# One normalisation and one gate of a fused conditioning kernel moved ahead of the hidden layer's work on VectorE and ScalarE

## The chip, the cores and the metric

The kernel runs on one core of a Trainium2 chip. The metric is the device time of one execution in microseconds, and the median over the runs is what counts. The engines are TensorE (PE in the profile; its weight loads are listed as PEld), VectorE (DVE), ScalarE (ACT), GpSimd (POOL) and SyncE (SP, which here only issues transfers). Each engine works through its own list of instructions in order, and the lists are tied together by semaphores.

## The reference

The input x is 8 x 1024 tokens of 512 features. Cut to what matters:

```python
h = ln(ln(x, pw_g[pathway], pw_b[pathway]), cp_g[kind], cp_b[kind])   # two norms, gathered rows
t = ln(x, tm_g[kind], tm_b[kind]);  s = ln(x, ms_g[scale], ms_b[scale])
m, n, r = x + mlp_ln(memory), x + mlp_ln(noise), x + mlp_ln(resource) # one row per batch
cat = [w0*h, w1*t, w2*m, w3*n, w4*r, w5*s]                            # w = softmax(aw)
x = x + ln(silu(cat @ int_W1 + int_b1) @ int_W2 + int_b2, int_g, int_be)
x = x + clip((x * style) @ weight.T * dcoef + bias, -256, 256)        # modulated linear layer
```

All in float32. The output has the shape of x.

## The kernel before

The 8192 tokens are cut into 16 groups of 512 (`GROUPS`, `GROUP`), and each group into 4 tiles of 128 tokens (`TPG`). Features lie on the partitions in 4 chunks of 128 (`C`), so nearly every product is a 128x128 weight block by 128x512 activations. To hold float32 accuracy each operand is split in a high part and a low remainder, and each product is three matmuls: high by high, low by high, high by low. ScalarE writes the high parts (`split_...`, and the second instruction of `hidden`), VectorE the low parts (`low_...`).

All lists are written out by hand, one turn of `for i in range(1, GROUPS)` on each engine. In turn i TensorE does the products of t and s (`unit_t`, `unit_s`), the transposes of h (`turn_h`), the products of h (`unit_h`), then for the group before it the modulated layer (`unit_y(i - 1, o)`, L1223 to L1226), then the products of x (`unit_x(i, o)`, L1190 to L1192), the transposes of the next group's statistics (`rows_in(n)`, L1123), and the second layer (`unit_u(i, o)`, L1210 to L1213) with three small products between (`gain("t", n, o)`, L1131), each of which multiplies the selected table rows of the next group. Here n is i + 1, and f is 4n, the number of the next group's first tile.

Between `unit_x` and `unit_u` lies the hidden layer. `hidden(i, o)` on ScalarE waits for `pre_ready` of chunk o, which `unit_x(i, o)` gives, applies Silu (L502) and copies the high part to `hi_c` (L504). `low_hid(i, o)` on VectorE (L802) forms the low part `lo_c`. `unit_u(i, 0)` takes them chunk by chunk:

```python
for c in range(C):
    pe.wait_ge(hid_hi, i * C + c + 1)
    ...                                     # two matmuls with hi["c"]
    pe.wait_ge(hid_lo, i * C + c + 1)
    last = ...                              # one matmul with lo["c"]
```

`gain("t", n, 0)` behind it waits for `rows_ready`, the end of three steps: `pick_rows(n)` on VectorE (L756), `split_rows(n)` on ScalarE (L497), `low_rows(n)` on VectorE (L762).

The h branch of the next group is prepared a tile at a time, on VectorE, GpSimd and ScalarE. For tile t: `x_moment` and `expand_stat`; `first_norm(t)` (L734 to L745) works on the table rows that `gather_gb` fetched; `rstd_a(t)` on GpSimd (L387) takes the reciprocal root `ra`; `second_norm(t)` on VectorE (L750) waits for the rows that `gather_gc(t)` (L375) fetched, and increments `q_done`; `gate(t)` on ScalarE (L474) waits for `q_done` and for `a_rstd`, and multiplies by `ra`. `gather_gc(t + 1)` writes the one buffer `gc`, and so waits for `second_norm(t)`. `finish(i - 1, o)` (L864, L866) clips a chunk of the group before and adds it to the output; it waits for `y_out(i - 1, o)` on ScalarE (L539), and that for `unit_y`.

Of the kernel before, what the change touches and what calls it, by code (L numbers as in the profile page):

```python
# [19 lines left out]
TPG = GROUP // P  # L20
# [29 lines left out]
def build(nc, x, x_turned, sel, idx_pw, idx_k, pw_table, cp_table, mlp_x, mem_w1, noi_res_w1, mlp_w2, mlp_rows, row_src,  # L50
          tab_src, int_w1, int_w2, cols_in, b2_row, aw, weight_t, affine_t, eye, sel_cmp, out):
    with ExitStack() as ctx:
# [153 lines left out]
        def y_place(i, o):  # L206
            return tmp["b"][:, o, :] if i == GROUPS - 2 else ug[:, o, :]
# [26 lines left out]
        def gb_tile(t):  # L234
            return gb_stage if t == 3 else gb[:, gb_slot(t) % GBUF]
# [223 lines left out]
        def _(act):  # L459
# [11 lines left out]
            def gate(t):  # L471
                act.wait_ge(q_done, t + 1)
                act.wait_ge(a_rstd, t + 1)
                nc.scalar.activation(gb_tile(t)[:, 1, :], gb_tile(t)[:, 0, :], ACT.Copy, scale=ra[:, t % 2, :]).then_inc(gate_done, 1)  # L474

            def split_t(i, c):
                act.wait_ge(t_raw, i * C + c + 1)
                nc.scalar.activation(hi["a"][:, c, :], tmp["a"][:, c, :], ACT.Copy).then_inc(t_hi, 1)  # L478

            def split_s(i, c):  # L480
                act.wait_ge(s_raw, i * C + c + 1)
                nc.scalar.activation(hi["b"][:, c, :], tmp["b"][:, c, :], ACT.Copy).then_inc(s_hi, 1)  # L482

            def split_h(i, j):
                bank = filled(act, "h", i, j)
                after(act, u_ready, i * C)
                nc.scalar.activation(hi["c"][:, :, j * P:(j + 1) * P], bank.rearrange("p (c t) -> p c t", c=C), ACT.Copy).then_inc(h_hi, 1)  # L487
# [18 lines left out]
            def u_out(i, o):  # L506
                act.wait_ge(u_ready, i * C + o + 1)
                if o < 3:
                    after(act, root_ready, i)
                else:  # L510
                    act.wait_ge(sq_added, 3 * i + 1)
                nc.scalar.activation(sq[o], uy[:, u_use(i, o) % 2, :], ACT.Square, bias=b2c[:, 0, o:o + 1]).then_inc(sq_done, 1)
                after(act, y_done, min(i - 1, GROUPS - 3) * C + o + 1)
                nc.scalar.activation(ug[:, o, :], uy[:, o % 2, :], ACT.Identity, bias=b2c[:, 1, o:o + 1],
                                     scale=cols[:, COL_G, o:o + 1]).then_inc(uy_read, 1)

            def split_sum(i):
                act.wait_ge(sq_added, 3 * i + 3)
                nc.scalar.activation(sum_r[:, 0, :], sq0[:], ACT.Copy).then_inc(sum_hi, 1)
# [14 lines left out]
            def y_out(i, o):  # L534
                act.wait_ge(y_ready, i * C + o + 1)
                act.wait_ge(x1_raw, i * C + o + 1)
                if i == GROUPS - 2:
                    act.wait_ge(pre_ready, GROUPS * C)
                nc.scalar.activation(y_place(i, o), uy[:, o % 2, :], ACT.Identity, bias=cols[:, COL_BIAS, o:o + 1],  # L539
                                     scale=dcoef[:, o, i // 2:i // 2 + 1]).then_inc(uy_read, 1)  # L540
# [94 lines left out]
            for i in range(1, GROUPS):  # L635
                n, more = i + 1, i + 1 < GROUPS
                u_out(i - 1, 3)
                split_t(i, 2)
                split_sum(i - 1)
                split_t(i, 3)  # L640
                split_s(i, 0)
                split_s(i, 1)
                split_h(i, 0)
                read_var(i - 1)
                split_s(i, 2)
                if i == 1:
                    nc.scalar.activation(w_hi["l1"][:], raw_w["l1"], ACT.Copy).then_inc(hi_done["l1"], 1)
                split_h(i, 1)
                split_s(i, 3)
                split_h(i, 2)  # L650
                gate(i * TPG + 3)
                split_h(i, 3)
                for c in range(C):
                    split_x1(i - 1, c)
                for c in range(C):
                    split_x(i, c)
                if more:
                    y_out(i - 1, 0)
                    y_out(i - 1, 1)
                    gate(n * TPG)  # L660
                    y_out(i - 1, 2)
                    gate(n * TPG + 1)
                    y_out(i - 1, 3)
                for o in range(C):
                    hidden(i, o)
                if more:
                    split_rows(n)
                u_out(i, 0)
                if more:
                    split_t(n, 0)  # L670
                    gate(n * TPG + 2)
                u_out(i, 1)
                add_be(i, 0)
                if more:
                    split_t(n, 1)
                add_be(i, 1)
                u_out(i, 2)
                add_be(i, 2)
                add_be(i, 3)
# [14 lines left out]
        def _(dve):  # L694
# [52 lines left out]
            def second_norm(t):  # L747
                gc_arrived(dve, t)
                g = gb_tile(t)[:, 0, :]
                nc.vector.scalar_tensor_tensor(out=g, in0=g, scalar=mva[:, t % 2, 0:1], in1=gc_tile(t),  # L750
                                               op0=ALU.subtract, op1=ALU.mult).then_inc(q_done, 1)
# [48 lines left out]
            def low_hid(i, o):  # L800
                dve.wait_ge(hid_hi, i * C + o + 1)
                nc.vector.tensor_tensor(lo["c"][:, o, :], tmp["c"][:, o, :], hi["c"][:, o, :].bitcast(F32), ALU.subtract).then_inc(hid_lo, 1)  # L802
# [58 lines left out]
            def finish(i, o):  # L861
                dve.wait_ge(uy_read, y_use(i, o) + 1)
                place = y_place(i, o)
                nc.vector.tensor_scalar(place, place, CLAMP, -CLAMP, ALU.min, ALU.max).then_inc(clipped, 1)  # L864
                dve.wait_ge(clipped, i * C + o + 1)
                nc.vector.tensor_tensor(xT[:, i % 2, o, :], place, xT[:, i % 2, o, :], ALU.add).then_inc(y_done, 1)  # L866
# [155 lines left out]
            for i in range(1, GROUPS):  # L1022
                n, more = i + 1, i + 1 < GROUPS
                f = n * TPG
                low_t(i, 2)
                add_square(i - 1, 3)
                make_t(i, 3)
                make_s(i, 0)
                low_sum(i - 1)
                low_t(i, 3)  # L1030
                low_s(i, 0)
                make_s(i, 1)
                low_h(i, 0)
                low_s(i, 1)
                make_s(i, 2)
                if more:
                    x_moment(f)
                if i == 1:
                    dve.wait_ge(dco_in, 1)
                    inverse_root(small[:, 1], dcoef[:], small[:, 0], link, dco_ready)  # L1040
                    dve.wait_ge(dco_ready, 1)
                find_root(i - 1)
                low_h(i, 1)
                make_s(i, 3)
                low_s(i, 2)
                low_s(i, 3)
                first_norm(f - 1)
                low_h(i, 2)
                second_norm(f - 1)
                low_h(i, 3)  # L1050
                all_x1(i - 1)
                for c in range(C):
                    low_x(i, c)
                if more:
                    x_moment(f + 1)
                    expand_stat(f)
                    expand_stat(f + 1)
                    first_norm(f)
                    finish(i - 1, 0)
                    second_norm(f)  # L1060
                    first_norm(f + 1)
                    finish(i - 1, 1)
                    second_norm(f + 1)
                    x_moment(f + 2)
                    finish(i - 1, 2)
                    x_moment(f + 3)
                    expand_stat(f + 2)
                    first_norm(f + 2)
                    expand_stat(f + 3)
                    finish(i - 1, 3)  # L1070
                low_hid(i, 0)
                low_hid(i, 1)
                low_hid(i, 2)
                if more:
                    pick_rows(n)
                low_hid(i, 3)
                if more:
                    low_rows(n)
                    second_norm(f + 2)
                    make_t(n, 0)  # L1080
                    low_t(n, 0)
                add_square(i, 1)
                if more:
                    make_t(n, 1)
                    low_t(n, 1)
                add_square(i, 2)
                if more:
                    make_t(n, 2)
# [365 lines left out]
```

## Time and profile before

| | |
|---|---|
| median of 3 runs | 1205.75 us |
| lowest, highest | 1205.17, 1207.49 us |
| profiled execution, its own time | 1205.75 us |
| its span, first to last instruction | 1204.0 us |
| TensorE busy | 1168.7 us (97%) |
| VectorE busy | 945.9 us (79%) |
| ScalarE busy | 548.6 us (46%) |
| GpSimd busy | 228.5 us (19%) |
| mean granted TensorE clock | 0.994 of full speed |

The profiled execution has the median's time, and 1.75 us of it lie outside the span. Times in the timeline are microseconds from the span's start. In a row of the timeline the first two numbers are the start and the duration, then come engine, line, operation, output and inputs, and in square brackets the idle time just before the instruction and what ended it. An instruction may start a little before the one ahead of it on the engine has ended, since the engines are pipelined.

### The profile page before, as it was taken

What the parts mean: (1) busy time and instruction counts of PE and PEld (TensorE: products, weight loads), DVE (VectorE), ACT (ScalarE), POOL (GpSimd) and SP (SyncE); (2) the same over time, 40 slices, a digit from 0 to 9 for tenths busy, and PEclk for the clock granted to TensorE, in tenths of its full rate; (3) what the DMA queues carried; (4) which work ended last, traced back from release to release, by engine and by line L of the source; (5) the groups of instructions that cost most, each with busy time, mean ns of one, the idle gap of its engine ahead of it and who ended that gap; (6) DMA issues with size and microseconds to landing.
All of it is one profiled execution on the core that took longest, in us unless ns stands there. A gap on an engine that the chain in (4) does not pass through costs nothing.

```text
span 1204.0 us, 15227 instructions
## 1 busy us (share of the span) xinstructions
PE 1168.7 (97%) x5268; PEld 947.9 (79%) x5268; DVE 945.9 (79%) x1755; ACT 548.6 (46%) x849; POOL 228.5 (19%) x268
## 2 busy tenths in 40 slices
PE   5899899999999999999999999999999999999996
PEld 3567688888888888888888888888888888888884
DVE  7897887968788786878878688797878879687736
ACT  3546244453634446363453635345363444536352
POOL 3521211202121121112103111210212112021000
PEclk9999899999999999999999999999999999999998
DMA  9941231412333142233313223231323314122001
GB/s 320 347 159 42 70 121 43 142 59 88 103 97 120 36 140 69 79 112 96 112 35 124 77 86 121 70 131 42 105 86 97 120 43 142 60 88 88 27 1 69
DMA packets 52011, 119.50 MB, mean 99 GB/s; under 512 B 6464, under 2 KB 6848, under 8 KB 51840
## 3 DMA queue, kind: packets, MB, share of 16 engines
q1 hardware_dynamic: 36512, 67.58, 17.7%
q0 software_dynamic: 14336, 50.34, 12.7%
q8 instruction: 42, 0.69, 0.2%
q10 hardware_dynamic: 1088, 0.62, 0.2%
q14 instruction: 33, 0.27, 0.1%
HBM read 101.74 MB, written 16.78 MB: 98 GB/s over the span
## 4 chain that ended last, share of the span: by engine, by line
PE 91%; DVE 4%; DMA 2%; issue 1%; SPq 1%; POOL 1%; ACT 1%; DVEq 0%; ACTq 0%
PE pre L1152 14%; PE pre L1156 13%; PE pre L1159 13%; PE pre L1190 5%; PE pre L1192 5%; PE pre L1191 5%; PE uy L1210 5%; PE uy L1211 5%; PE uy L1213 5%; PE uy L1226 5%; PE uy L1223 5%; PE uy L1224 5%; PE turn L1131 2%; PE turn L1115 2%; DMA early_hi_l<-affine_t 2%; PE pre L1173 1%
## 5 line engine op out<-in xcount | busy, mean ns | idle before, releaser
L369 POOL DMA_INDIRECT gb<-pw_table,pw_ids x63 | 66.3, 1053 | 332.6 <-PE turn L1115 317.8
L1223 PE MATMUL uy<-hi_a,w_hi_l 128*128 128x512 f32 x256 | 100.5, 392 | 4.7 <-ACT hi_a L532 4.7
L1210 PE MATMUL uy<-hi_c,w_hi_w 128*128 128x512 f32 x256 | 101.4, 396 | 0.0
L1226 PE MATMUL uy<-lo_a,w_hi_l 128*128 128x512 f32 x256 | 100.6, 393 | 0.7 <-DVE lo_a L848 0.7
L1224 PE MATMUL uy<-hi_a,w_lo_l 128*128 128x512 f32 x256 | 100.3, 392 | 0.0
L1211 PE MATMUL uy<-hi_c,w_lo_w 128*128 128x512 f32 x256 | 100.0, 391 | 0.0
L1213 PE MATMUL uy<-lo_c,w_hi_w 128*128 128x512 f32 x256 | 99.9, 390 | 0.0
L1190 PE MATMUL pre<-hi_b,w_hi_x 128*128 128x512 f32 x256 | 99.8, 390 | 0.0
L1192 PE MATMUL pre<-lo_b,w_hi_x 128*128 128x512 f32 x256 | 99.7, 389 | 0.0
L1191 PE MATMUL pre<-hi_b,w_lo_x 128*128 128x512 f32 x256 | 99.6, 389 | 0.0
L387 POOL TENSOR_TENSOR ra<-vea,half 128x1 f32<-128x1 f32 x64 | 42.5, 664 | 281.3 <-DVE vea L745 281.3
L777 DVE TENSOR_TENSOR lo_a<-tmp_a,hi_a 128x512 fp32r<-128x512 f32 x64 | 44.1, 690 | 63.3 <-ACT hi_a L478 63.3
L474 ACT ACTIVATE gb<-gb,ra 128x512 f32<-128x512 f32 x63 | 45.5, 722 | 103.3 <-DVE gb L750 101.4
L482 ACT ACTIVATE hi_b<-tmp_b 128x512 fp32r<-128x512 f32 x64 | 40.5, 632 | 113.1 <-DVE tmp_b L783 113.1
L539 ACT ACTIVATE ug<-uy,cols,dcoef 128x512 f32<-128x512 f32 x60 | 46.6, 777 | 96.6 <-PE uy L1226 89.7
L793 DVE TENSOR_TENSOR lo_c<-turn,hi_c 128x512 fp32r<-128x512 f32 x64 | 44.1, 689 | 57.9 <-ACT hi_c L487 57.7
L532 ACT ACTIVATE hi_a<-xT,style 128x512 fp32r<-128x512 f32 x64 | 46.4, 725 | 85.5 <-DVE xT L844 56.9
L382 POOL TENSOR_TENSOR stat<-vex,half 128x1 f32<-128x1 f32 x64 | 39.8, 622 | 218.9 <-DVE vex L718 218.3
L502 ACT ACTIVATE tmp_c<-pre,biasc 128x512 f32<-128x512 f32 x64 | 44.1, 689 | 79.2 <-PE pre L1192 74.3
L375 POOL DMA_INDIRECT gc<-cp_table,k_ids x62 | 64.2, 1036 | 56.5 <-DVE gb L750 46.6
L1152 PE MATMUL pre<-hi_b,w_hi_s 128*128 128x512 f32 x256 | 73.2, 408 | 0.0
L1152 PE MATMUL pre<-hi_a,w_hi_t 128*128 128x512 f32 x256 | 71.6, 402 | 0.0
(218 smaller groups left out, 2893.7 us busy)
## 6 DMA issues: line engine op xcount, KB each, us to landing
xT<-x_turned SPq DMA_DIRECT2D x64, 256.0 KB, 2.8
out_turned<-xT SPq DMA_DIRECT2D x64, 256.0 KB, 2.1
xt<-x_in SPq DMA_DIRECT2D x62, 256.0 KB, 2.6
sel_in<-sel_ids SPq DMA_DIRECT2D x16, 192.0 KB, 2.4
raw_s<-int_w SPq DMA_DIRECT2D x2, 512.0 KB
raw_h<-int_w SPq DMA_DIRECT2D x1, 1024.0 KB, 23.2
early_hi_w<-mlp_w SPq DMA_DIRECT2D x1, 1024.0 KB, 19.8
raw_w<-mlp_w SPq DMA_DIRECT2D x1, 1024.0 KB, 22.0
```

The lines of the kernel that those rows point to most:

```text
L1152: pe.matmul(pre[:, o, :], w_hi[n][:, c, o * P:(o + 1) * P], hi[ring][:, c, :], start=first, stop=False)
L1156: pe.matmul(pre[:, o, :], w_lo[n][:, c, o * P:(o + 1) * P], hi[ring][:, c, :], start=False, stop=False)
L1159: last = pe.matmul(pre[:, o, :], w_hi[n][:, c, o * P:(o + 1) * P], lo[ring][:, c, :], start=False, stop=False)
L1190: pe.matmul(pre[:, o, :], w_hi["x"][:, c, cut], hi["b"][:, c, :], start=False, stop=False)
L1191: pe.matmul(pre[:, o, :], w_lo["x"][:, c, cut], hi["b"][:, c, :], start=False, stop=False)
L1192: last = pe.matmul(pre[:, o, :], w_hi["x"][:, c, cut], lo["b"][:, c, :], start=False, stop=c == C - 1 and (i > 0 or o > 1))
L1210: pe.matmul(bank, w_hi["w2"][:, c, cut], hi["c"][:, c, :], start=c == 0, stop=False)
L1211: pe.matmul(bank, w_lo["w2"][:, c, cut], hi["c"][:, c, :], start=False, stop=False)
L1213: last = pe.matmul(bank, w_hi["w2"][:, c, cut], lo["c"][:, c, :], start=False, stop=c == C - 1)
L1223: pe.matmul(bank, w_hi["l1"][:, c, cut], hi["a"][:, c, :], start=c == 0, stop=False)
L1224: pe.matmul(bank, w_lo["l1"][:, c, cut], hi["a"][:, c, :], start=False, stop=False)
L1226: last = pe.matmul(bank, w_hi["l1"][:, c, cut], lo["a"][:, c, :], start=False, stop=c == C - 1)
```

## The change

In VectorE's list `second_norm(f + 2)` moves from behind `low_rows(n)` to behind `finish(i - 1, 3)`, and so ahead of `low_hid(i, 0)` to `low_hid(i, 3)`, `pick_rows(n)` and `low_rows(n)`. In ScalarE's list `gate(n * TPG + 2)`, which is `gate(f + 2)`, moves from behind `u_out(i, 0)` and `split_t(n, 0)` to behind `y_out(i - 1, 3)`, and so ahead of `hidden(i, 0)` to `hidden(i, 3)`, `split_rows(n)`, `u_out(i, 0)` and `split_t(n, 0)`. Both hold for i from 1 to 14. No instruction is added or removed, and the lists of TensorE, GpSimd and SyncE stay as they are.

```diff
@@ ScalarE, for i in range(1, GROUPS)
                     y_out(i - 1, 3)
+                    gate(n * TPG + 2)
                 for o in range(C):
                     hidden(i, o)
                 if more:
@@
                 u_out(i, 0)
                 if more:
                     split_t(n, 0)
-                    gate(n * TPG + 2)
                 u_out(i, 1)
@@ VectorE, for i in range(1, GROUPS)
                     first_norm(f + 2)
                     expand_stat(f + 3)
                     finish(i - 1, 3)
+                    second_norm(f + 2)
                 low_hid(i, 0)
                 low_hid(i, 1)
                 low_hid(i, 2)
@@
                 low_hid(i, 3)
                 if more:
                     low_rows(n)
-                    second_norm(f + 2)
                     make_t(n, 0)
                     low_t(n, 0)
```

## Rows read from the trace of the kernel before

**Rows 1.** The page's first part: busy time, share of the span, count of instructions
```profile
PE 1168.7 (97%) x5268; PEld 947.9 (79%) x5268; DVE 945.9 (79%) x1755; ACT 548.6 (46%) x849; POOL 228.5 (19%) x268
```
**Rows 2.** Stages: length, busy of PE, PEld, DVE, ACT, POOL, granted clock, DMA, GB/s
```profile
540.00:620.00 80.00, 80.00 (x364) 65.70 (x363) 62.20 (x116) 37.38 (x59) 14.84 (x18) 1.00 0.27 82
```
**Rows 3.** Waits of the weight loads, 150 to 1160 us: total, times, longest
```profile
PEld turn L1131 <- issue: 2.7, 14, 0.3
```
**Rows 4.** Timeline of TensorE around `unit_u` of one group
```profile
527.60 0.60 PE L1123 MATMUL turn<-eyes,expand 128*96 128x128 f32 x4
527.95 0.48 PE L1210 MATMUL uy<-hi_c,w_hi_w 128*128 128x512 f32 x1
...
530.56 0.39 PE L1213 MATMUL uy<-lo_c,w_hi_w 128*128 128x512 f32 x1
530.79 0.42 PE L1131 MATMUL turn<-rows,tab_t 96*128 96x512 f32 x1
```
**Rows 5.** Timeline of ScalarE in the same group
```profile
517.46 0.73 ACT L474 ACTIVATE gb<-gb,ra 128x512 f32<-128x512 f32 x1 [2.48 <-DVE gb L750]
518.09 0.77 ACT L539 ACTIVATE ug<-uy,cols,dcoef 128x512 f32<-128x512 f32 x1
519.64 0.69 ACT L502 ACTIVATE tmp_c<-pre,biasc 128x512 f32<-128x512 f32 x1 [0.79 <-PE pre L1192]
...
528.52 0.63 ACT L504 ACTIVATE hi_c<-tmp_c 128x512 fp32r<-128x512 f32 x1
529.06 0.61 ACT L497 ACTIVATE rows<-sel_in 96x512 fp32r<-96x512 f32 x1
```
**Rows 6.** Timeline of VectorE in the same group
```profile
494.89 0.69 DVE L793 TENSOR_TENSOR lo_c<-turn,hi_c 128x512 fp32r<-128x512 f32 x1 [2.43 <-ACT hi_c L487]
...
516.67 0.75 DVE L750 SCALAR_TENSOR_TENSOR gb<-gb,mva,gc 128x512 f32<-128x512 f32 x1 [0.35 <-DMA gc<-cp_table,k_ids]
...
524.33 0.69 DVE L866 TENSOR_TENSOR xT<-ug,xT 128x512 f32<-128x512 f32 x1
524.94 1.28 DVE L802 TENSOR_TENSOR lo_c<-tmp_c,hi_c 128x512 fp32r<-128x512 f32 x2
...
528.24 0.74 DVE L756 SCALAR_TENSOR_TENSOR sel_in<-sel_in,cmp,turn 96x512 f32<-96x512 int32 x1 [1.08 <-PE turn L1123]
...
529.91 0.68 DVE L762 TENSOR_TENSOR rows<-sel_in,rows 32x512 fp32r<-32x512 f32 x1
```
**Rows 7.** Timeline of GpSimd in the same group
```profile
512.96 1.26 POOL L375 DMA_INDIRECT gc<-cp_table,k_ids  x1 [1.26 <-DVE gb L750]
...
517.71 1.00 POOL L375 DMA_INDIRECT gc<-cp_table,k_ids  x1 [1.70 <-DVE gb L750]
...
523.69 0.65 POOL L387 TENSOR_TENSOR ra<-vea,half 128x1 f32<-128x1 f32 x1 [2.32 <-DVE vea L745]
```
**Rows 8.** `rows_in` on TensorE: first of 14 groups, the odd one, the last
```profile
171.93 0.60 PE L1123 MATMUL turn<-eyes,expand 128*96 128x128 f32 x4
...
598.73 0.60 PE L1123 MATMUL turn<-eyes,expand 128*96 128x128 f32 x4
...
1096.88 0.60 PE L1123 MATMUL turn<-eyes,expand 128*96 128x128 f32 x4
```
**Rows 9.** End of `finish(i - 1, 3)` on VectorE, the same three groups
```profile
169.07 0.69 DVE L866 TENSOR_TENSOR xT<-ug,xT 128x512 f32<-128x512 f32 x1
...
597.36 0.69 DVE L866 TENSOR_TENSOR xT<-ug,xT 128x512 f32<-128x512 f32 x1
...
1093.70 0.69 DVE L866 TENSOR_TENSOR xT<-ug,xT 128x512 f32<-128x512 f32 x1
```
**Rows 10.** Two stages of the prologue, the columns of Rows 2
```profile
50.00:55.00 5.00, 1.86 (x14) 0.84 (x8) 4.81 (x9) 2.92 (x6) 3.22 (x3) 1.00 0.95 338
...
130.00:135.00 5.00, 5.00 (x15) 3.99 (x14) 4.76 (x9) 1.17 (x2) 0.80 (x2) 0.53 0.17 52
```
**Rows 11.** The idle time of TensorE ahead of the second of these stages
```profile
129.43 1.11 PE L1115 MATMUL turn<-eyes,gb 128*128 128x128 f32 x4 [4.98 <-DVE lo_c L793]
```

## The prediction

> **What bounds the kernel now.** I read the page's first part, then the stages, the waits of TensorE, and the timelines of all engines around the moved lines. The page has TensorE busy for 97% of the span [rows 1]. In a stage of 80 us from the middle it is busy for all 80, at full clock [rows 2]. The list of waits has no wait of TensorE's matmuls between 150 and 1160 us; what its weight loads wait for at `gain("t", n, 0)` is 2.7 us in 14 groups [rows 3]. So in the loop TensorE sets the time: from one `rows_in` to the next, 527.60 and 598.73, it takes 71.13 us [rows 4, 8], and whatever makes it wait is added to the end.
>
> What matters then is how near to TensorE's need each input comes. In the group shown, `unit_u(i, 0)` starts at 527.95, its last matmul at 530.56, and `gain("t", n, 0)` at 530.79 [rows 4]. That gain waits for `low_rows(n)`, which ends at 529.91 + 0.68 = 530.59 [rows 6], 0.20 us before the gain starts. There is no slack behind `low_rows`. The hidden layer's first Silu has much: it starts at 519.64, as soon as `unit_x(i, 0)` is done [rows 5], and its chunk is wanted at 527.95.
>
> **The change, step by step,** replayed in that group.
>
> 1. `second_norm(f + 2)` now starts behind `finish(i - 1, 3)`. The finish starts at 524.33 and the next instruction at 524.94 [rows 6], so the norm starts at 524.94 and, at 0.75 us as its neighbour [rows 6], ends at 525.69. Its other inputs are there: the gather of `gc` was issued at 517.71, and the one before it, issued at 512.96, let its reader start at 516.67, 3.71 us later [rows 6, 7]; that makes 521.42.
>
> 2. `gate(f + 2)` stands at the head of ScalarE's list from the end of `y_out(i - 1, 3)`, 518.86, on. It waits for the norm; `ra` is ready at 523.69 + 0.65 = 524.34 [rows 7] and is not the last. The neighbouring gate starts at 517.46, 0.04 us after the end of its norm (517.42) [rows 5, 6]. So the gate starts at 525.73, and the instruction behind it 0.63 us later (517.46 to 518.09) [rows 5]: at 526.36.
>
> 3. What is queued behind the gate is all of `hidden`. Its first Silu starts at 526.36 in place of 519.64, 6.72 us late. Until now the four came one by one as `unit_x` finished chunks; now all four inputs are there (the last at about 527.8) and they run without a break. The copy follows its Silu by about 0.72 us (519.64, Silu 0.69, plus 0.03) and the next instruction follows the copy by 0.54 (528.52 to 529.06) [rows 5]: 1.26 us each. The copies end at 527.71, 528.97, 530.23 and 531.49.
>
> 4. `low_hid(i, 2)` starts 0.04 after the third copy, 530.27. `pick_rows(n)` follows 0.61 later at 530.88 and ends, with 0.74 [rows 6], at 531.62. `low_hid(i, 3)` starts 0.08 before that end, as the 524.94 row does before the end of the one ahead of it, at 531.54, and ends with the same 0.69 at 532.23. `split_rows(n)` on ScalarE runs from 531.66 to 532.27, and `low_rows(n)` from 532.31 to 532.99.
>
> 5. TensorE: the first chunk is there in time (527.71 against 527.95). Then it waits at each low part and high part in turn; the last matmul of `unit_u(i, 0)` starts at about 532.23 + 0.20 = 532.43, and `gain("t", n, 0)` at 532.99 + 0.20 = 533.19. Before it was 530.79. The price is 2.40 us in this group, and the longest chain through it is DVE, gate, three hiddens, the picked rows.
>
> 6. The price depends on where VectorE stands. `finish(i - 1, 3)` starts 3.27 us ahead of `rows_in` here. In the 14 groups that the change touches it does so by 2.86 us in the first and 3.18 in the last; the mean of all 14 is 3.03, with one at 1.37 (597.36 and 598.73) [rows 8, 9]. The count runs over one `rows_in` and one finish per group. So the mean price is 2.40 + (3.27 - 3.03) = 2.64 us.
>
> 7. The sum: 14 x 2.64 = 37.0 us. The span goes from 1204.0 to 1241.0; the profiled execution's own time is the median of the runs, so I forecast 1205.75 + 37.0 = 1242.7 us.
>
> **What is costed at nothing.** The norm and the gate leave the place between `low_rows` and `make_t(n, 0)` and the one behind `split_t(n, 0)`. No wait of TensorE hangs there, so nothing comes back; if one did, the most would be the 2.7 us of [rows 3]. The transfers keep their order and distance to TensorE: SyncE's and GpSimd's lists are unchanged, and the moved norm is 5.7 us early for the next gather, which only fills `gc` sooner. The stall does not feed itself either: VectorE idles 2.43 us for the last transpose of h (494.89) [rows 6], so each group's lateness starts afresh from TensorE, whatever the group before lost. If that cover were gone the price would grow from group to group.
>
> **Bounds.** The back-to-back pace of Silu and copy doesn't stand in the trace of before. From above I bound it by no overlap at all, 0.72 + 0.63 + 0.04 = 1.39 us, which delays the third copy by 0.26 us (two paces), so 2.90 a group. From below, the path over the picked rows could cost nothing (were `split_rows` and `low_rows` quicker than shown); then only the last matmul of `unit_u(i, 0)` counts, 532.43 against 530.56, 1.87 us, and with the 0.24 of step 6, 2.11. I take the middle one, since 0.54 is a row of the same engine and copy. More groups like the odd one cost 1.9 us each; I allow two more. That makes 1205.75 + 14 x 2.11 = 1235.3 to 1205.75 + 14 x (2.90 + 0.24) + 3.8 = 1253.5. This is the likeliest case's own range.
>
> **The rivals.**
>
> *The clock falls.* In each group TensorE would now run in pieces for 5 us, with stops of half a microsecond. After 4.98 us of idling [rows 11] the stage from 130 to 135 us was granted 0.53 of the clock, nearly all of it at the level of 1.2 GHz, not 2.4 [rows 10]. From 129.43 on that is about 5.2 us at half speed, a loss of 2.6 us. Once a group it makes 14 x 2.6 = 36.4 us more, 1279 us. Against it: from 50 to 55 us TensorE was busy for 1.86 of 5 us and was granted 1.00 [rows 10]. Here it would be busy for over half. I give it 4%.
> The Trainium skill (TensorE: Matmul & The Clock Gate, on how the oscillation bites in real kernels) tells of kernels in which TensorE waits in every turn of a loop and starts cold again each time; by that rule 1279 would be the time, and by the trace's stage at full clock 1242.7.
>
> *A gather comes last.* If the rows of `gc` landed after VectorE's arrival, the norm, and all behind it on both engines, would wait for GpSimd's transfer. The margin is 524.94 - 521.42 = 3.5 us. A landing 5 us later than shown in each group would cost 1.5 us more in each, 1264 us. It has no row in its favour: 4%.
>
> *Not slower.* The chain ahead of the gate would have to be over sooner. It decides at 530.59 for `low_rows`: the norm must start 2.4 us earlier, at 522.54 or before. VectorE waits 0.35 us for the gather ahead of it [rows 6]; all the rest is its own work. If VectorE were to arrive that early, the cost would be nil: 1205.75 us. 4%.
>
> *Faster.* If the hidden layer were covered as in the last case and the freed place behind `low_rows` fed TensorE sooner, the waits of [rows 3] would go: 1205.75 - 2.7 = 1203 us. 2%.
>
> **Chances.** My forecast has 86%, the clock 4, the gather 4, no change 4, faster 2. The measurement of this kernel tells 0.2% from no change, 2.4 us. Slower then has 94%, the same 4, faster 2. The range for 8 in 10 is the likeliest case's own, 1235 to 1254, which leaves out the other cases and, for what the bounds may have missed, some 5 in 100 of its own.
>
> **What would show it.** In the changed kernel ScalarE idles about 7 us ahead of L474 for L750, once a group, and the wait of L502 for L1192 shrinks. The Silus start 6.7 us late and run every 1.26 us. TensorE waits inside L1210 to L1213 for L504 and L802, some 1.9 us a group, and at L1131 for L762, some 0.5 us. `rows_in` comes every 73.5 to 74 us. The clock stays at 1.00 in the loop. I am wrong if the pace of Silu and copy is another, if VectorE's place ahead of the gate moves, if the stops of TensorE cost clock, or if its waits within `unit_u` are hidden in a way that the last group's rows don't show.

## The result and the profile after

The changed kernel takes 1243.28 us (median of 4 runs, 1240.94 to 1244.84) against 1205.53 us before. The ratio is 1.0308, with a 95% interval from 1.0288 to 1.0327: slower by 37.8 us between the medians and by 37.1 us by the ratio, where 37.0 had been forecast. The execution profiled, a fifth one, took 1244.63 us, of which the span is 1242.8.

The page's first part, for [rows 1]: the matmuls' summed time has grown with the waits inside their groups, and nothing was added on any engine: the counts are the same.

```profile
PE 1202.5 (97%) x5268; PEld 948.5 (76%) x5268; DVE 946.8 (76%) x1755; ACT 548.0 (44%) x849; POOL 229.0 (18%) x268
```

A busy share of 97% for PE is no longer a bound: the weight loads, PEld, fell from 79% to 76%. PE counts as busy while a matmul's modelled end runs into the next one, so waits of about a quarter of a microsecond between matmuls hide in it. What the weight loads wait for between 150 and 1200 us (total, times, longest) shows them. Three of its lines, of which only the last stood there in the kernel before, with 2.7 us [rows 3]; 56 and 42 times are four and three times in each of 14 groups:

```profile
PEld uy L1213 <- DVE lo_c L802: 22.4, 56, 0.4
PEld uy L1210 <- ACT hi_c L504: 13.8, 42, 0.3
PEld turn L1131 <- issue: 9.2, 14, 0.7
```

The same group as in [rows 4], on TensorE, now with `rows_in` at 541.14:

```profile
541.14 0.60 PE L1123 MATMUL turn<-eyes,expand 128*96 128x128 f32 x4
541.50 0.48 PE L1210 MATMUL uy<-hi_c,w_hi_w 128*128 128x512 f32 x1
...
542.05 0.44 PE L1213 MATMUL uy<-lo_c,w_hi_w 128*128 128x512 f32 x1
542.50 0.50 PE L1210 MATMUL uy<-hi_c,w_hi_w 128*128 128x512 f32 x1
...
543.23 0.50 PE L1213 MATMUL uy<-lo_c,w_hi_w 128*128 128x512 f32 x1
543.75 0.50 PE L1210 MATMUL uy<-hi_c,w_hi_w 128*128 128x512 f32 x1
...
545.73 0.49 PE L1213 MATMUL uy<-lo_c,w_hi_w 128*128 128x512 f32 x1
546.60 0.47 PE L1131 MATMUL turn<-rows,tab_t 96*128 96x512 f32 x1 [0.38 <-DVE rows L762]
```

Chunk by chunk the first matmul now starts 1.00 to 1.25 us behind that of the chunk before (541.50, 542.50, 543.75), where it was 0.69 to 0.79: TensorE runs at the pace of `hidden`. The last of `unit_u(i, 0)` starts 4.59 us behind `rows_in` (2.96 before), the gain 5.46 us behind (3.19 before).

ScalarE in that group, for [rows 5]:

```profile
539.24 0.73 ACT L474 ACTIVATE gb<-gb,ra 128x512 f32<-128x512 f32 x1 [6.87 <-DVE gb L750]
539.87 0.67 ACT L502 ACTIVATE tmp_c<-pre,biasc 128x512 f32<-128x512 f32 x1
540.58 0.63 ACT L504 ACTIVATE hi_c<-tmp_c 128x512 fp32r<-128x512 f32 x1
541.12 0.67 ACT L502 ACTIVATE tmp_c<-pre,biasc 128x512 f32<-128x512 f32 x1
...
544.30 0.63 ACT L504 ACTIVATE hi_c<-tmp_c 128x512 fp32r<-128x512 f32 x1
545.11 0.63 ACT L497 ACTIVATE rows<-sel_in 96x512 fp32r<-96x512 f32 x1 [0.17 <-DVE sel_in L756]
```

It idles 6.87 us ahead of the gate, while the inputs of three of the hiddens come ready one by one, and then runs them without a break, 1.25 us apart. VectorE, for [rows 6]:

```profile
537.86 0.69 DVE L866 TENSOR_TENSOR xT<-ug,xT 128x512 f32<-128x512 f32 x1
538.47 0.74 DVE L750 SCALAR_TENSOR_TENSOR gb<-gb,mva,gc 128x512 f32<-128x512 f32 x1
541.24 0.69 DVE L802 TENSOR_TENSOR lo_c<-tmp_c,hi_c 128x512 fp32r<-128x512 f32 x1 [2.03 <-ACT hi_c L504]
...
544.34 0.74 DVE L756 SCALAR_TENSOR_TENSOR sel_in<-sel_in,cmp,turn 96x512 f32<-96x512 int32 x1
544.99 0.68 DVE L802 TENSOR_TENSOR lo_c<-tmp_c,hi_c 128x512 fp32r<-128x512 f32 x1
545.77 0.68 DVE L762 TENSOR_TENSOR rows<-sel_in,rows 32x512 fp32r<-32x512 f32 x1
```

The norm is where it was replayed to be, 2.67 us ahead of `rows_in`; behind it VectorE waits 2.03 us for ScalarE, which had waited for VectorE. The clock played no part in the loop: a stage of 60 us (same columns as [rows 2]), in which PEld is 45.96 of 60 in place of 65.70 of 80, was granted 1.00.

```profile
580.00:640.00 60.00, 58.46 (x255) 45.96 (x254) 43.67 (x83) 28.98 (x46) 11.07 (x14) 1.00 0.31 93
```

### The profile page after: what moved, and what is told of

It is laid out like the page before. It is cut to its first block, busy times and chain, and to the rows that moved or that the text cites. A ratio compares the mean times of both kernels' runs of the same rounds, so it can differ in the third digit from the quotient of the medians.

```text
span 1242.8 us, 15227 instructions
## 1 busy us (share of the span) xinstructions
PE 1202.5 (97%) x5268; PEld 948.5 (76%) x5268; DVE 946.8 (76%) x1755; ACT 548.0 (44%) x849; POOL 229.0 (18%) x268
## 4 chain that ended last, share of the span: by engine, by line
PE 51%; DVE 27%; issue 8%; ACT 6%; DMA 6%; POOL 1%; SPq 1%; DVEq 0%; POOLq 0%; ACTq 0%
PE pre L1152 10%; PE pre L1156 10%; PE pre L1159 9%; DMA gc<-cp_table,k_ids 4%; PE uy L1210 4%; PE uy L1211 4%; PE uy L1213 4%; DVE ug L841 3%; DVE lo_a L848 3%; DVE lo_b L798 3%; PE turn L1131 2%; PE turn L1115 2%; ACT tmp_c L502 2%; DVE raw L714 2%; DVE gb L737 2%
## 5 line engine op out<-in xcount | busy, mean ns | idle before, releaser
L1210 PE MATMUL uy<-hi_c,w_hi_w 128*128 128x512 f32 x256 | 105.9, 414 | 2.0 <-ACT hi_c L504 1.1
L1213 PE MATMUL uy<-lo_c,w_hi_w 128*128 128x512 f32 x256 | 105.7, 413 | 0.1
L802 DVE TENSOR_TENSOR lo_c<-tmp_c,hi_c 128x512 fp32r<-128x512 f32 x64 | 43.9, 689 | 53.9 <-ACT hi_c L504 53.9
```

Source lines behind the costliest of these rows:

```text
L1210: pe.matmul(bank, w_hi["w2"][:, c, cut], hi["c"][:, c, :], start=c == 0, stop=False)
L1213: last = pe.matmul(bank, w_hi["w2"][:, c, cut], lo["c"][:, c, :], start=False, stop=c == C - 1)
```

## Where the 38.8 us of the span lie

From the first to the last of the 14 `rows_in` (172.86 to 1131.58) it is 958.7 us against 924.95 [rows 8]: 33.8 us for 13 stalls, and the fourteenth, 2.3 us, lies behind. The loop's first `rows_in` is 0.9 us late, from the prologue, which the change doesn't touch. The clock differed there too, as shown further down; whether that is the reason stays open. The rest, 1.8 us, is in the tail, where both kernels wait 4.70 us for `hi_a`. The two stages of 5 us from the end of that wait, after (first fence) and before:

```profile
1221.79:1226.79 5.00, 4.44 (x8) 2.14 (x8) 4.93 (x8) 2.00 (x3) 0.00 (x0) 0.50 0.00 0
1226.79:1231.79 5.00, 4.87 (x13) 3.85 (x14) 3.97 (x8) 0.95 (x2) 0.00 (x0) 0.56 0.28 105
```

```profile
1184.76:1189.76 5.00, 4.44 (x8) 2.13 (x8) 4.93 (x8) 2.01 (x3) 0.00 (x0) 0.53 0.00 0
1189.76:1194.76 5.00, 4.88 (x21) 3.80 (x22) 3.90 (x8) 1.66 (x3) 0.00 (x0) 1.00 0.28 105
```

After the same idle time the clock stayed at its lower level for both stages in one execution and for one in the other: 13 matmuls against 21 in the second, and eight matmuls at 0.23 us are the 1.8 us. That is a difference between executions, not the change's: two of the kernels below have it the other way round. One that keeps both moves (the norm behind `expand_stat(f + 3)`) was granted 0.52 and 1.00 in these two stages, and one without the change (`find_root(0)` behind `second_norm(7)`) 0.50 and 0.50.

## The experiments

All are timed against the kernel before on the same chip. "Mean gain" is the mean distance of `gain("t", n, 0)` from `rows_in` over the 14 groups, read from the timeline; 3.20 before, 5.73 in the changed kernel. Fourteen times the difference should be the loss.

**The norm's move alone.**

```diff
                     finish(i - 1, 3)
+                    second_norm(f + 2)
...
                     low_rows(n)
-                    second_norm(f + 2)
```

> Only second_norm moves on VectorE; the gate stays where it was. If the price is ScalarE's wait behind the gate, this costs nothing: ahead of pick_rows VectorE idles 1.08 us, which takes in the norm's 0.67, so the time is that of before, 1205.5 us, within 0.2%. If the rival holds, that the norm itself pushes low_hid and the picked rows back, it costs 0.67 us in each of 14 groups, 9.4 us: 1215 us.

Measured: 1207.06 us (12 runs) against 1207.67 (23), ratio 0.9995 (0.9986 to 1.0005). Mean gain 3.19. VectorE of a group with `rows_in` at 526.45:

```profile
523.88 0.74 DVE L750 SCALAR_TENSOR_TENSOR gb<-gb,mva,gc 128x512 f32<-128x512 f32 x1
524.55 1.89 DVE L802 TENSOR_TENSOR lo_c<-tmp_c,hi_c 128x512 fp32r<-128x512 f32 x3
527.09 0.74 DVE L756 SCALAR_TENSOR_TENSOR sel_in<-sel_in,cmp,turn 96x512 f32<-96x512 int32 x1 [0.65 <-PE turn L1123]
```

The idle time ahead of `pick_rows`, 1.08 us in [rows 6], still is 0.65 us, and `pick_rows` starts 0.64 us behind `rows_in` as before. This half of the change is free; the price is the gate's. The other half alone would deadlock by its order (the gate would wait for a norm that stands behind the hiddens it holds up), and was not tried.

**The gate behind one hidden.** On top of the changed kernel:

```diff
                     y_out(i - 1, 3)
-                    gate(n * TPG + 2)
                 for o in range(C):
+                    if more and o == 1:
+                        gate(n * TPG + 2)
                     hidden(i, o)
```

> The changed kernel with the gate behind hidden(i, 0) instead of ahead of it: three hiddens are queued behind it in place of four. By the chain (gate, then the hiddens at 1.25 us each, then the picked rows) gain(t, n, 0) comes 1.25 us sooner than in the changed kernel, at about 4.2 us from rows_in in place of 5.46: 14 x 1.25 = 17.5 us below it, 1225 us. If instead what costs is the gate's own time on ScalarE (0.63 us a group), or the clock, the place behind one hidden changes nothing, 1243 us.

Measured: 1226.94 us, ratio 1.0158 (1.0140 to 1.0175). Mean gain 4.51.

**The gate behind two hiddens.** The same with `o == 2`.

> The same with the gate behind hidden(i, 1). By the chain the third Silu starts at -1.2 us from rows_in (-2.5 before), and the fourth at 0.2 as before, since TensorE's unit_x is the later one; only groups in which VectorE is late pay, some 3 us in all: 1206 to 1209 us. If any gate ahead of a hidden costs in proportion to the hiddens behind it, it is half of the price, 1224 us.

Measured: 1209.55 us (12 runs), ratio 1.0019 (1.0007 to 1.0032), which is 2.3 us where some 3 were expected. Mean gain 3.30. ScalarE, in a group with `rows_in` at 527.66:

```profile
525.79 0.73 ACT L474 ACTIVATE gb<-gb,ra 128x512 f32<-128x512 f32 x1 [2.02 <-DVE gb L751]
526.41 0.67 ACT L502 ACTIVATE tmp_c<-pre,biasc 128x512 f32<-128x512 f32 x1
527.12 0.63 ACT L504 ACTIVATE hi_c<-tmp_c 128x512 fp32r<-128x512 f32 x1
527.86 0.69 ACT L502 ACTIVATE tmp_c<-pre,biasc 128x512 f32<-128x512 f32 x1
```

The last Silu starts 0.20 us behind `rows_in` here, as before: its input comes then. The gate starts at about the same moment in all three kernels. What changes is how many hiddens stand behind it: four cost 2.5 us a group, three 1.3, two 0.1. Each one is 1.25 us, down to where TensorE's `unit_x` sets their pace again.

**Odd groups only.** Both moves, but only for i odd (`if i % 2:` at the new places, `if i % 2 == 0:` at the old ones).

> The change in the 7 odd groups only, the 7 even ones as before. If each group's lateness starts afresh from TensorE, half the price: 7 x 2.5 = 17.7 us, 1223 us. If the lateness is carried from group to group, the untouched groups between let it run off and the price is well below half, under 1216 us.

Measured: 1226.26 us, ratio 1.0154 (1.0136 to 1.0172), half of 3.08%. Mean gain 4.49. The groups between have their gains at 3.19 us: nothing is carried over.

**The norm earlier, the gate still first.**

```diff
                     first_norm(f + 2)
+                    second_norm(f + 2)
                     expand_stat(f + 3)
                     finish(i - 1, 3)
-                    second_norm(f + 2)
```

> The changed kernel, but with second_norm(f + 2) directly behind first_norm(f + 2) on VectorE, ahead of expand_stat(f + 3) and finish(i - 1, 3); the gate stays ahead of all four hiddens. If VectorE's arrival at the norm sets the price, the gate starts 1.4 us sooner (at about -3.2 us from rows_in, where ra comes ready at -3.26) and so does everything to the gain: 5.46 - 1.4 = 4.1 us in place of 3.19 before. With the late groups 1.1 to 1.2 us in each of 14: 1222 us. If the gate's place in ScalarE's list alone costs, whatever VectorE does, it stays at 1243 us.

Measured: 1229.97 us, ratio 1.0189 (1.0174 to 1.0203). Mean gain 4.72. The direction was right, and the size short by a third: 13.3 us less than the changed kernel, not 21. VectorE, then GpSimd and ScalarE, in a group with `rows_in` at 535.00:

```profile
531.00 0.74 DVE L750 SCALAR_TENSOR_TENSOR gb<-gb,mva,gc 128x512 f32<-128x512 f32 x1
```

```profile
531.16 0.99 POOL L387 TENSOR_TENSOR ra<-vea,half 128x1 f32<-128x1 f32 x1 [2.32 <-DVE vea L745]
```

```profile
532.24 0.72 ACT L474 ACTIVATE gb<-gb,ra 128x512 f32<-128x512 f32 x1 [5.92 <-POOL ra L387]
```

The norm was done at 531.74, as early as meant. But the gate waits for GpSimd's `ra` now, and that took 0.99 us where it had taken 0.65 [rows 7]; in the loop of this kernel it took 0.98 or 0.99 us 14 times, once a group, and in the loop of the changed one never.

**Both: norm early, gate behind one hidden.**

> Both edits: the norm directly behind first_norm(f + 2), and the gate behind hidden(i, 0). The gate then starts at -3.2 us, the second Silu at -2.6, the third at -1.35 and the fourth at 0.2 as before, since unit_x(i, 3) is the later one. TensorE should wait in none but the odd group: 1205 to 1208 us. If prices add instead of overlapping (16.5 for the norm early, less 17.5 for the place), it would fall below before, to about 1204 or less, which would need TensorE to gain something; the chain theory says it can't.

Measured: 1212.85 us (6 runs), ratio 1.0054 (1.0037 to 1.0071); mean gain 3.57. Above the forecast, for the same reason: the late `ra` puts the last Silu at 0.24 to 0.56 us in nine of the groups, not 0.20, and the four groups in which the gate is later still (0.77 to 1.93 us) have no slack left.

**The norm behind `expand_stat(f + 3)`,** to test the long `ra`.

```diff
                     first_norm(f + 2)
                     expand_stat(f + 3)
+                    second_norm(f + 2)
                     finish(i - 1, 3)
-                    second_norm(f + 2)
```

> The changed kernel with second_norm(f + 2) behind expand_stat(f + 3), ahead of finish(i - 1, 3): 0.35 us later on VectorE than in norm_early. There ra (L387 on GpSimd) took 0.99 us beside the norm and ended 0.4 us behind it, and the gate waited for ra. If that length comes from the norm running beside it, ra takes 0.65 us here, the norm (start -3.7, end -3.0 us from rows_in) is the last again, and the gate starts at -2.9 us, no later than in norm_early although the norm is: 1229 us. If ra is 0.99 here too, the gate stays at -2.8. If VectorE's arrival alone counted, the gate would come 0.35 us later than in norm_early, 5 us more: 1235 us.

Measured: 1226.54 us, ratio 1.0165 (1.0149 to 1.0181). Mean gain 4.57. VectorE, GpSimd and ScalarE, with `rows_in` at 536.07:

```profile
532.32 0.74 DVE L750 SCALAR_TENSOR_TENSOR gb<-gb,mva,gc 128x512 f32<-128x512 f32 x1
```

```profile
532.13 0.55 POOL L387 TENSOR_TENSOR ra<-vea,half 128x1 f32<-128x1 f32 x1 [2.32 <-DVE vea L745]
```

```profile
533.10 0.72 ACT L474 ACTIVATE gb<-gb,ra 128x512 f32<-128x512 f32 x1 [5.81 <-DVE gb L750]
```

The norm stands 0.25 us later than in the kernel before this one (3.75 against 4.00 ahead of `rows_in`) and the gate 0.2 us earlier (2.97 against 2.76). By the mean gains that is 2.2 us in all; the medians lie 3.4 us apart, but the two ratios' intervals overlap. `ra`, which now starts 0.19 us ahead of the norm and not 0.16 us behind it, takes 0.55 us, though both still overlap. So it isn't overlap as such. It isn't the order alone either. In nearly every group the `ra` of another tile starts just behind a `low_h`. Of that instruction's two inputs one, `turn`, lies in PSUM, where TensorE has put it, and only one in SBUF, where both of the norm's lie. VectorE and GpSimd, in the kernel with the norm early, whose `ra` behind the norm took 0.99 us:

```profile
571.10 0.69 DVE L793 TENSOR_TENSOR lo_c<-turn,hi_c 128x512 fp32r<-128x512 f32 x1
```

```profile
571.25 0.55 POOL L387 TENSOR_TENSOR ra<-vea,half 128x1 f32<-128x1 f32 x1 [9.91 <-DVE vea L745]
```

GpSimd is as late behind VectorE as with the norm, and takes 0.55 us. The Trainium skill (SBUF — State Buffer, SBUF: two separate sides) says that VectorE and GpSimd share a pair of ports which the one that starts first holds for its whole instruction, when VectorE's instruction has two inputs in SBUF. The trace agrees for GpSimd: 0.99 us behind the norm, 0.55 us ahead of it or behind `low_h`. The other half, that the norm would wait in its turn when `ra` starts first, it doesn't show: the norm takes 0.74 us both times.

**A version faster than both.** The clock rival rested on TensorE's idle 4.98 us in the turn i = 1 [rows 11]. Its cause is the same kind of thing: `low_h(1, 1)`, whose end lets TensorE overwrite a buffer that both use (`turn`), stands on VectorE behind `find_root(0)`, eight instructions long (L818 to L825). There, besides, the root's first instruction came just behind a long one of GpSimd with two SBUF inputs. GpSimd, then VectorE, in the kernel before:

```profile
118.80 4.61 POOL L438 TENSOR_TENSOR w_lo_l<-raw_l,w_hi_l 128x2048 fp32r<-128x2048 f32 x1 [4.87 <-ACT w_hi_l L647]
```

```profile
118.95 4.74 DVE L818 TENSOR_SCALAR root<-sq 128x512 int32<-128x512 int32 x1
...
128.69 0.68 DVE L793 TENSOR_TENSOR lo_c<-turn,hi_c 128x512 fp32r<-128x512 f32 x1
```

From the kernel before, `find_root(0)` alone is moved, in the turn i = 1. First behind `low_s(1, 2)`:

```diff
-                find_root(i - 1)
+                if i > 1:
+                    find_root(i - 1)
                 low_h(i, 1)
                 make_s(i, 3)
                 low_s(i, 2)
+                if i == 1:
+                    find_root(i - 1)
                 low_s(i, 3)
```

> The kernel before, with one other order on VectorE in the turn i = 1 only: find_root(0), 10 us long there, stands behind low_h(1, 1), make_s(1, 3) and low_s(1, 2) instead of ahead of them. By the same theory (what an in-order list delays is what stands behind a long or waiting instruction) TensorE's idle time of 4.98 us at 129.43 us goes, and with it the stage at half clock (2.6 us), if nothing else behind find_root comes late: up to 7.6 us less, 1198 us. The rival: low_s(1, 3), first_norm(7) and the next gate come 2 us late in their turn and TensorE waits there instead; then the gain is under 2 us.

Measured: 1206.66 us (12 runs), ratio 1.0004 (0.9994 to 1.0014). The rival was right: the root is 4.3 us shorter there (L818 takes 0.41), but TensorE waits 0.58 us for `low_s(1, 3)` and 3.50 us for a gate that comes late, and behind that wait the clock falls too (0.56 from 135 to 140 us).

Then behind `second_norm(7)`, ahead of `low_h(1, 3)`:

```diff
                 second_norm(f - 1)
+                if i == 1:
+                    find_root(i - 1)
                 low_h(i, 3)
```

> The same, but find_root(0) only behind second_norm(7), ahead of low_h(1, 3). All products of s and h of that turn are fed first; x1 of group 0 comes late instead, and unit_y(0, 0) needs it about 10 us after. If that cover is enough, up to 7.6 us less than before, 1198 us; if not, TensorE waits at L1223 for hi_a and the gain is 2 to 5 us.

Measured: 1201.55 us (6 runs) against 1206.81, ratio 0.9965 (0.9951 to 0.9979): faster than the kernel before by 4.2 us by the ratio, 5.3 between the medians. The stage from 130 to 135 us, for the second of [rows 10]:

```profile
130.00:135.00 5.00, 4.10 (x21) 3.01 (x20) 4.83 (x8) 0.60 (x1) 2.98 (x3) 1.00 0.82 265
```

The wait for `hi_a` that was named as the danger doesn't come. TensorE waits 0.90 us there in place of 4.98 and keeps its full clock: the loop's first `rows_in` comes at 165.13, 6.8 us sooner [rows 8]. Less than that reaches the end; in the profiled execution 2.0 us of it goes in the tail, where the clock again took longer to come back (12 matmuls in the second stage, not 21).

Last, one place further, behind `low_h(1, 3)`:

```diff
                 low_h(i, 3)
+                if i == 1:
+                    find_root(i - 1)
                 all_x1(i - 1)
```

> root_last with find_root(0) one place later, behind low_h(1, 3). TensorE's remaining wait of 0.90 us for lo_c at L1159 goes, and x1 of group 0 comes no later than there: 0.9 us below root_last's 1201.5, 1200.6 us, against 1206.8 before. If x1 is now what comes late, TensorE waits at L1223 instead and it is no better than root_last.

Measured: 1204.14 us (11 runs), ratio 0.9980 (0.9970 to 0.9990). The 0.90 us are gone, but the place is no better than the one before it; the two intervals overlap, and in the profiles the loop's last `rows_in` comes 4.75 us later than there (1094.94 against 1090.19). TensorE's waits of the loop's first turn:

```profile
PE turn L1126 <- DVE expand L728: 1.2, 1, 1.2
PE uy L1216 <- DVE lo_c L802: 0.9, 1, 0.9
PE uy L1229 <- DVE lo_a L848: 0.7, 1, 0.7
```

VectorE idles 3.11 us for the copy of the last transpose first and starts the root only then (132.51 instead of 127.99), and all behind it is 4 us later. A place behind a wait is worth less than the same place ahead of it.

The three waits make 2.8 of the 4.75 us. Most of the rest is clock, which fell behind the wait of 1.2 us: six matmuls start 0.43 us apart and not 0.23. The stages from 165 to 170 us and from 170 to 175, which had 1.00 in the kernel before and with the root one place sooner:

```profile
165.00:170.00 5.00, 2.90 (x13) 1.90 (x12) 4.79 (x12) 2.39 (x4) 0.64 (x1) 0.90 0.45 138
170.00:175.00 5.00, 5.00 (x19) 3.98 (x18) 3.83 (x6) 2.31 (x4) 0.00 (x0) 0.76 0.56 161
```

## Why the prediction was right

*TensorE sets the time, and `low_rows` has no slack* (the first part): right. In the kernel with two hiddens behind the gate, a last Silu at 0.24 us instead of 0.20 already puts the gain at 3.24 us instead of 3.19.

*Steps 1 and 2, the norm and the gate:* right to 0.05 us (norm 2.67 us ahead of `rows_in`, forecast 2.66; gate 1.90, forecast 1.87). ScalarE's idle time, forecast at about 7 us, is 6.87.

*Step 3, the hiddens without a break:* the mechanism was right. Their pace was taken as 1.26 us and is 1.24 to 1.25; the Silu takes 0.67 us here and not 0.69. The upper bound set for the pace, 1.39, was far off.

*Steps 4 and 5, the picked rows and TensorE:* the gain stands 5.46 us behind `rows_in`, forecast 5.59. So the price of that group is 2.27 us and not 2.40. Within `unit_u(i, 0)` 1.63 us are lost, forecast 1.87, and at the gain 0.64 more, forecast 0.53. The gap from VectorE's end to TensorE's start, taken as 0.20 us at both places, is 0.06 us at the last matmul (545.67 to 545.73) and 0.15 at the gain (546.45 to 546.60); VectorE's own two ends come 0.10 and 0.08 us sooner than forecast.

*Step 6, where VectorE stands:* the mean lead of `finish(i - 1, 3)` is 3.02 us, forecast 3.03, with the same odd group (1.77 us). In the same group VectorE waits 2.25 us for the gather of `gc` before and 1.83 us after, so its lateness is no accident of one execution; why that gather is slow stays open. That the price is set by VectorE's place holds group by group: the lead and the distance of the gain add up to 8.74 or 8.75 us in each of the 14, the odd one too (1.77 and 6.97).

*Step 7, the sum:* 37.0 us forecast, 37.8 measured. In the profile the loop's part is 36.1 us; the mean gain makes it 14 x (5.73 - 3.20) = 35.4. The forecast was 0.9 to 1.6 us too high for the loop, and the profiled execution has 2.7 us from the prologue and the tail, which are no part of the forecast. So the mechanism is right and the size within 5%; that the medians meet the forecast within 0.8 us is in part luck.

*The bounds* were less sound than the middle. The 2.90 us a group of the upper one already hold the 0.24 of step 6, which is then added again: worked out once, the range ends at about 1250 and not at 1253.5. The lower one took 1.87 us within `unit_u(i, 0)` as sure, and only 1.63 were lost there. The result lies inside either way.

*What was costed at nothing:* right. The norm's leaving gives TensorE nothing (ratio 0.9995), and half of the groups cost half.

*The rivals:* the clock stayed at 1.00 in the loop, also in the group with the most waiting (granted 1.00 from 615 to 620 us). The Trainium skill (TensorE: Matmul & The Clock Gate, HAM oscillation) tells of a loop whose turns each start cold behind a wait. Here the 14 turns didn't. But waits in pieces are not safe as such: in the last kernel above the clock fell in the one turn in which TensorE waited 1.2 and 0.9 us close behind each other. And the row that spoke against the rival, 50 to 55 us with TensorE busy for 1.86 of 5 us at 1.00 [rows 10], was good for that execution only. The same stretch of the prologue in the changed kernel, and the next one:

```profile
50.00:55.00 5.00, 1.55 (x9) 1.11 (x9) 4.87 (x9) 3.52 (x7) 3.33 (x4) 0.86 0.95 351
55.00:60.00 5.00, 5.00 (x13) 3.89 (x13) 3.44 (x8) 2.37 (x2) 3.65 (x4) 0.50 0.92 346
```

So the forecast was right that the clock would hold, and its reason for giving the rival only 4% was weak. No gather came last at the moved norm, which starts right behind the finish in all 14 groups. TensorE gained nothing anywhere in the loop.

| place of the gate (norm) | mean gain, us | 14 x (gain - 3.20) | ratio |
|---|---|---|---|
| old place, norm moved | 3.19 | 0 | 0.9995 |
| behind two hiddens | 3.30 | 1.4 | 1.0019 |
| behind one, norm early | 3.57 | 5.2 | 1.0054 |
| first, odd groups only | 4.49 | 18.1 | 1.0154 |
| behind one | 4.51 | 18.3 | 1.0158 |
| first, norm behind expand | 4.57 | 19.2 | 1.0165 |
| first, norm early | 4.72 | 21.3 | 1.0189 |
| first (the change) | 5.73 | 35.4 | 1.0308 |

The ratios of the seven that are slower give 2.3, 6.5, 18.6, 19.1, 19.9, 22.8 and 37.1 us of 1206: each is 0.5 to 1.7 us above the third column, and the intervals of the ratios reach 1.5 to 2.4 us to either side. So one number of the timeline carries nearly all.

## What to carry to other kernels

On an engine that works in order, an instruction moved forward moves its wait forward too: ask when its inputs come, not how long it runs, and count what now stands behind it until the next instruction whose input is later still. Replaying one group from the rows of the timeline, with the release gaps that the same rows show, came within 0.13 us a group at the gain. Where one wait is shortened, look up the other input of the same instruction; it may come last by then, and may itself be slowed by what another engine started just ahead of it. And one stage in which the clock held doesn't show that it will hold: look at the same stage in more than one execution.

## What the runs showed of the hardware

GpSimd's reciprocal root of 128x1 took 0.99 us when VectorE's norm with two SBUF inputs had started 0.16 us before it, 0.55 us when a subtraction with one input in PSUM had, and 0.55 us when it started 0.19 us ahead of the norm. The other way round, VectorE's 128x512 TENSOR_SCALAR took 4.74 us when it started 0.15 us behind a 4.61 us subtraction on GpSimd, and 0.41 to 0.44 us in the three kernels in which it came after. After the same idle time of 4.70 us, TensorE was granted 0.53 and then 1.00 of its clock in two stages of 5 us in one execution, and 0.50 and 0.56 in another, worth 1.8 us at the end. Fourteen groups that each lost 2.2 to 3.8 us to waits between `rows_in` and the gain left the clock at 1.00; in another kernel one turn with waits of 1.2 and 0.9 us had 0.90 and 0.76 of it granted in two stages.
